# A decoder layer on one core: the order of three pieces of work in the attention part

**Profiler page.** One profiled execution on the slowest core, in us unless ns is written; L12 is line 12 of the kernel. 1 busy time (PEld: TensorE's weight loads), 2 busy tenths in 40 slices (PEclk: granted clock), 3 DMA queues, 4 the chain that ended last, 5 costly groups with the idle time before them and its releaser, 6 DMA issues.

```text
span 2106.8 us, 45591 instructions
## 1 busy us (share of the span) xinstructions
PE 1981.4 (94%) x15488; PEld 1614.9 (77%) x15488; DVE 1610.5 (76%) x5784; ACT 928.2 (44%) x3481; POOL 772.3 (37%) x879
## 2 busy tenths in 40 slices
PE   5799999999999998989999999999998999999899
PEld 4688888878778876868888887888886677777687
DVE  4777777777777776667777777777777799999887
ACT  3445455444445444445545555545544222222333
POOL 2244433333333333322323333223232455555454
PEclk8999999999999999999999999999999999999999
DMA  5127311111111122111112111111104542323243
GB/s 187 57 74 147 93 52 52 51 61 51 51 52 52 61 87 75 41 61 51 51 51 75 68 51 52 51 52 51 61 31 148 150 120 89 88 88 88 96 141 121
DMA packets 71545, 162.25 MB, mean 77 GB/s; under 512 B 6657, under 2 KB 15233, under 8 KB 71185
## 3 DMA queue, kind: packets, MB, share of 16 engines
q1 hardware_dynamic: 62864, 142.54, 20.2%
q0 software_dynamic: 3840, 8.39, 2.2%
q10 hardware_dynamic: 4608, 8.39, 1.1%
HBM read 108.96 MB, written 50.41 MB: 76 GB/s over the span
## 4 chain that ended last, share of the span: by engine, by line
PE 69%; DVE 20%; issue 4%; ACT 4%; POOL 2%; DVEq 0%; DMA 0%; ACTq 0%; POOLq 0%
PE banks L504 16%; PE banks L564 14%; PE banks L519 9%; PE banks L1093 8%; PE banks L543 7%; PE banks L497 4%; PE banks L1299 4%; PE banks L529 4%; ACT pr L636 3%; DVE pr L840 2%; DVE m L816 2%; DVE terms L1125 2%; POOL xb L752 2%; DVE pr L857 2%; DVE banks L1139 1%
## 5 line engine op out<-in xcount | busy, mean ns | idle before, releaser
L636 ACT ACTIVATE pr<-pr,mx 128x128 f32<-128x128 f32 x1024 | 399.0, 391 | 446.8 <-DVE mx L840 446.8
L710 POOL TENSOR_TENSOR m<-m,rope_sb 128x512 f32<-128x512 f32 x160 | 207.6, 1297 | 517.3 <-ACT m L623 517.3
L504 PE MATMUL banks<-xTh,wh 128*128 128x256 f32 x1280 | 379.5, 296 | 6.3 <-DVE xTl L800 4.0
L504 PE MATMUL banks<-xTl,wh 128*128 128x256 f32 x1280 | 365.4, 285 | 0.0
L504 PE MATMUL banks<-xTh,wl 128*128 128x256 f32 x1280 | 364.7, 285 | 0.0
L1093 PE MATMUL banks<-kv,tap 128*128 128x288 f32 x1280 | 323.9, 410 | 12.7 <-DVE res L1149 10.8
L1093 PEld LDWEIGHTS banks<-kv,tap 128*128 128x128 f32 x1280 | 238.1, 190 | 98.1 <-issue 36.5
L504 PEld LDWEIGHTS banks<-xTh,wh 128*128 128x128 f32 x1280 | 249.0, 194 | 9.1 <-issue 4.0
L504 PEld LDWEIGHTS banks<-xTl,wh 128*128 128x128 f32 x1280 | 249.3, 195 | 0.0
L504 PEld LDWEIGHTS banks<-xTh,wl 128*128 128x128 f32 x1280 | 248.6, 194 | 0.0
L857 DVE TENSOR_SCALAR pr<-pr,rden 128x128 f32<-128x128 f32 x1024 | 240.4, 298 | 9.1
(11 more groups left out here) (108 smaller groups left out, 3791.5 us busy)
## 6 DMA issues: line engine op xcount, KB each, us to landing
tap<-padded_taps SPq DMA_DIRECT2D x64, 256.0 KB, 3.4
kk<-in_ctxt SPq DMA_DIRECT2D x64, 192.0 KB, 3.5
x_in<-in_x SPq DMA_DIRECT2D x16, 512.0 KB, 3.8
xt_split<-xTh SPq DMA_DIRECT2D x16, 512.0 KB, 2.7
xt_split<-xTl SPq DMA_DIRECT2D x16, 512.0 KB, 4.1
xb<-in_x SPq DMA_DIRECT2D x16, 512.0 KB, 4.6
factors<-in_factors POOLq DMA_DIRECT2D x8, 1024.0 KB, 8.6
x_part_rows<-x SPq DMA_DIRECT2D x16, 512.0 KB, 3.1
```

What stands on the lines that cost most here:

```text
L504: last = pe.matmul(wP[:, h * T:(h + 1) * T], w[:, n, c, h * P:(h + 1) * P], a[:, s, c, :], start=(c == 0 and i == 0), stop=(c == KD - 1 an ...
L636: act.activation(pr[:, s, a, cols], pr[:, s, a, cols], ACT.Exp, bias=mx[:, s, i:i + 1], scale=-1.0, accum_out=ac[:, s, i:i + 1])
L710: pool.tensor_tensor(m2[:, s], m2[:, s], rope_sb[:, 1 if i == 0 else 0, 1:3], ALU.mult).then_inc(sin_ready, 1)
```

**Timings so far.**

- time, median of 3 runs: 2103.28 us (2103.21 to 2108.77)
- the profiled execution's own time, and its span: 2108.62 us, 2106.8 us
- TensorE busy: 1981.4 us, 94%
- VectorE busy: 1610.5 us, 76%
- ScalarE busy: 928.2 us, 44%
- GpSimd busy: 772.3 us, 37%
- TensorE busy from 120 to 900 us (first half): 748.15 of 780 us, granted clock 0.99
- TensorE busy from 1000 to 1660 us (second half): 634.32 of 660 us, granted clock 1.00
- TensorE busy from 30 to 60 us (first round): 20.72 of 30 us, granted clock 0.79
- VectorE's residual sum (L888) waiting for GpSimd's L752: 37.2 us in 15 times
- GpSimd idle before the sink operation (L727) ahead of L752, window of rows 1: 4.70 us
- VectorE's scaling by 1/sum (L857, four of 128x128): 0.88 us; 1.92 us in one record beside GpSimd's L710
- VectorE idle before its low-part subtractions (L806) of the output weights, two records of the first round: 1.55 and 2.41 us
- GpSimd, one 128x1024 f32 operation (L1047): 2257 ns
- chain that ended last: TensorE 69%, VectorE 20%, issue 4%, ScalarE 4%, GpSimd 2%

**Reference program.**

```python
x = x + attention(layernorm(x), qkv_w, qkv_b, out_w, out_b, sinks)    # x: 16 x 256 x 512
x = x + xattn(ctx, ctx, layernorm(x), ssm_kernel, D, 8)               # long convolution per channel
x = x + ffn(layernorm(x), factors, bias)                              # sum of 8 factors, one product

def attention(x, ...):            # 32 query heads, 8 key/value heads, head size 64
    q, k, v = split(x @ qkv_w.T + qkv_b)
    q, k = rope(q), rope(k)
    logits = q @ k.T / 8          # causal, sliding window of 128; masked to -inf
    m = max(logits)
    e = exp(logits - m)
    w = e / (sum(e) + exp(sinks - m))
    return (w @ v) @ out_w.T + out_b
```

**Modification.** Three pieces of work are reordered or handed over. GpSimd's sum of `xb` and the output bias stands ahead of the sink operation of its step instead of at the step's end. In the second half the `x1` transposes on TensorE stand behind the scores and the values of their step, and their copy on ScalarE behind that of the values' high part. In the first round the low parts of the four output weight tiles are made by GpSimd instead of VectorE.

```diff
--- before.py
+++ after.py
@@ -578,14 +578,14 @@
                         unit(y, p, n)
                     if x_next(y, p, j):
                         x_transposes(y.window(p) + 1, p % 4 - 1)
-                    elif x1_here(y, p, j):
-                        x1_transposes(y.window(p) - 3, p % 4 - 1,
-                                      (QM + 1) * 2 * B if y.drain else (QM + 1) * y.window(p) + 1 + p % 4)
                     if j == 0 and y.here(p, 2):
                         scores(y, p)
                     u, jj = (p - 4, 1) if j == 0 else (p - 3, 0)
                     if y.here(u, 0):
                         pv(y, u, jj)
+                    if x1_here(y, p, j):
+                        x1_transposes(y.window(p) - 3, p % 4 - 1,
+                                      (QM + 1) * 2 * B if y.drain else (QM + 1) * y.window(p) + 1 + p % 4)
                     for s in parts_of(y, p, j):
                         out_projection(y, p, s)
         bodies(body)
@@ -673,11 +673,11 @@
                         bent(y, p, rope_index(n))
                     if x_next(y, p, j):
                         x_high(y.window(p) + 1, (p // 4 + 1) % 2, p % 4 - 1, y.m + p // 4)
-                    elif x1_here(y, p, j):
-                        x1_evac(y.window(p) - 3, p % 4 - 1)
                     u, jj = (p - 4, 1) if j == 0 else (p - 3, 0)
                     if y.here(u, 0):
                         o_high(y, u, jj)
+                    if x1_here(y, p, j):
+                        x1_evac(y.window(p) - 3, p % 4 - 1)
                     if y.here(p, 2):
                         exps(y, p, j)
                     for i, n in split_now(y, p, j):
@@ -729,28 +729,37 @@
 
         power(veps, rstd, ve_ready, rstd_ready, 1)
 
+        def split_low(i, n):
+            src, _, _ = raw_of(i)
+            pool.wait_ge(lo_done, i)
+            pool.wait_ge(hi_done, i + 1)
+            pool.tensor_tensor(placed(n, wl, wol), src, placed(n, wh, woh).bitcast(F32), ALU.subtract).then_inc(lo_done, 1)
+
         def body(y):
             for p in range(8):
                 for j in range(2):
                     n = unit_of(p, j)
                     if n is not None and n != V_UNIT and not y.drain:
                         rotate(y, p, rope_index(n))
+                    if p % 4 == 1 and j == 0 and not y.first and not late(y, 2, p):
+
+                        pool.wait_ge(xb_landed, 16 * (y.window(p) - 1))
+                        for t in range(NT):
+                            last = pool.tensor_tensor(xb[:, t, :], xb[:, t, :], bo_sb[:], ALU.add)
+                        last.then_inc(xb_ready, 1)
                     if y.here(p, 2):
                         if y.first and p == 2 and j == 0:
                             pool.wait_ge(c_in, 16 * NCONST)
                         sinks_shifted(y, p, j)
+                    for i, n in split_now(y, p, j):
+                        if y.first and n >= NU:
+                            split_low(i, n)
                     if y.first and p == 0 and j == 0:
                         power(veps, rstd, ve_ready, rstd_ready, 2)
                     if p % 4 == 3 and j == 0 and x_after(y, p):
                         power(veps, rstd, ve_ready, rstd_ready, y.window(p) + 3)
                     if p % 4 == 0 and j == 0 and late(y, 3, p):
                         power(ve2, rs2, ve2_ready, rs2_ready, y.window(p) - 3 - B + 1)
-                    if p % 4 == 1 and j == 0 and not y.first and not late(y, 2, p):
-
-                        pool.wait_ge(xb_landed, 16 * (y.window(p) - 1))
-                        for t in range(NT):
-                            last = pool.tensor_tensor(xb[:, t, :], xb[:, t, :], bo_sb[:], ALU.add)
-                        last.then_inc(xb_ready, 1)
                 if y.number == 1:
                     if p > 0:
                         pool.wait_ge(f_in, 16 * p)
@@ -952,7 +961,8 @@
                     if sl in (1, 2) and late(y, 3, p):
                         ln2_end(y.window(p) - 3, sl - 1)
                     for i, n in split_now(y, p, j):
-                        split_low(i, n)
+                        if not (y.first and n >= NU):
+                            split_low(i, n)
                 if y.drain and p >= 4:
                     mix.factors_low(dve, p - 4)
         bodies(body)
```

**Outcome.** The edit saved 1.7% of the run time.

| | before | after |
|---|---|---|
| time, median | 2103.54 us of 4 (2103.21 to 2108.77) | 2068.48 us of 4 (2067.24 to 2068.88) |
| ratio, 95% interval | 1 | 0.9827 (0.981 to 0.9844) |
| profiled execution's own time, and span | 2108.62 us, 2106.8 us | 2068.88 us, 2067.1 us |
| TensorE, VectorE, GpSimd busy | 1981.4, 1610.5, 772.3 us | 1963.5, 1609.0, 781.9 us |

The kernel became 35.1 us faster; 24 were forecast.

The account below looks back on a forecast made before the run. The prediction took TensorE to bound the attention part, its few first-half gaps ending on VectorE. It summed 17 + 3 + 5 = 25 us off 2103.3 us to 2079 us, with a range of 2068 to 2093 us.

Parts of the forecast that it names:

- The first term: First half: GpSimd's sum put first in its step saves about 1.15 us a window, 15 times: 17 us.
- The sum may slow a VectorE scaling, at a place with slack: First half: the moved sum may slow a VectorE scaling by up to 1 us, where there is slack.
- the strongest way to a slower kernel: Earlier sum overlaps VectorE's scaling, 1 us hits TensorE every window, second half loses 0.6 us a window: about 2112 us.
- The second term: Second half: moved transposes gain 0.77 us, lose 0.6 us two steps later; net 0.2 us a window, 15 times: 3 us.
- The third term: First round: VectorE loses four subtractions of 1.22 us and the waits before them; gain 5 us, an estimate.

**Why the kernel became faster, and where the forecast went wrong.**

The direction was right; the size was not: 24 us were forecast, 35.1 us were measured (2103.54 to 2068.48 us), which is the fast end of the stated range of 2068 to 2093 us. The three terms were 17, 3 and 5 us. Their sum of 25 us gives 2078 us; the forecast said 2079. The steps that failed are the sizes of the first two terms, measured alone 4.7 and 6.3 us above their forecasts.

The main cause is the sum of residual rows and output bias on GpSimd in the first half. It used to start only after the step's sink operation, and VectorE stood 2.48 us for it in 15 windows (37.2 us in all). In 13 of them the stall went on to TensorE, the engine that bounds this part. With the sum alone put first in its step the kernel took 2084.57 us against 2106.28 us, 21.7 us less of the 35.

**The first term, the sum: 17 us forecast, 21.7 us measured.** The prediction put it as "about 1.15 us a window goes, 15 times: 17 us". The cause was named rightly; the price of a window and the number of windows were not, and one link was not seen. The forecast read the two idle times that VectorE's stall leaves on TensorE (0.76 us ahead of the probability transposes, 0.59 us ahead of the scores) and took 0.20 us off for a wait that would stay: 1.15 us a window. The traces show 1.73 us in a whole window. The 0.20 us did not stay, and behind the first idle time the next transposes also came 0.30 us later than they follow in an unbroken run (0.74 us against 0.44 us from start to start): this stall cost more than the idle time in brackets (0.76 + 0.30 + 0.59 = 1.65 us; the last 0.08 us is open). The 1.73 us were won in eleven windows in a row, 19.0 us, and not in 15: in two more a DMA issue on GpSimd spoiled the gain, and in the last two TensorE had not stood ahead of its transposes. The low price and the high count partly made up for each other.

The link that was not seen is a second delay of VectorE. Freed late, it ran its scaling beside a rotation of GpSimd, in 1.92 us instead of 0.88 us, in just those 13 windows in which TensorE stood 0.71 to 0.78 us. In the two windows in which VectorE waited 2.48 us too, but scaled in 0.88 us, the transposes had no idle time before them. From the rows of the window at 282 us, without these 1.04 us the transposes could have started 0.28 us before TensorE was free for them. So the idle time ahead of the transposes came of both delays together; this is read from the trace of before, and no run tests it.

The rest is in part clock. In some windows before, the scores right behind the stall took 2.84 us instead of 1.59 us, at a granted clock of 0.76 over 7 us, so partly at 1.2 GHz; the same work after, without the stall, had 1.00. The trace before has three such drops between 120 and 700 us, those of the two kernels that keep the stalls (only the weights' low parts moved, only the transposes moved) four and two, and the five traces without the ordinary windows' stalls none, their clock being 1.00 from 120 to 700 us. The later two in the trace before cost 1.65 us each. A number of drops that differs between executions would fit that the kernel before scatters (2103.21 to 2108.77 us) and the one after hardly does (2067.24 to 2068.88 us), but this is argued only: the other executions have no trace.

**"The sum may slow a VectorE scaling, at a place with slack": true of the ordinary windows only.** The scaling stretched from 0.88 to 1.65 us beside the sum. With no sum at all (the output bias left out there) the kernel was 7.3 us faster than with the sum moved (2077.26 against 2084.57 us). In ordinary windows the stretch costs 0.13 us net. In the two windows in which GpSimd issues a DMA just before, VectorE was held until the sum ended (in the second a 128x4 operation took 2.87 us instead of 0.16 us), TensorE waited 1 us again, and little was gained: the half window that ended at 183 us took 24.35 us with the sum moved, 24.21 us before and 21.64 us without it. By the traces these two windows make 4.6 us and the eleven ordinary ones 1.4 us of the 7.3 us; the rest stood ahead of the first sum or is open. The prediction had named a scaling slowed by 1 us and felt by TensorE in every window as the strongest way to a slower kernel; it came in two. The Trainium skill ("SBUF — State Buffer", section "Who interferes with whom") says that a VectorE instruction in a 2-port mode (which a tensor_scalar, as the scaling is, can enter), or one with two inputs in SBUF, and a GpSimd instruction that reads SBUF block each other wholly, the one that is issued first keeping the shared ports. The trace agrees for the ordinary window, where the sum's two additions end about 265.1 and 266.35 us, the 128x4 addition at 265.12 us, and the scaling, which starts at 265.37 us, at 267.02 us, 0.67 us behind the second. Why the small addition stood for both additions behind the DMA issue, and in an ordinary window for the first alone, is open.

**The second term, the transposes: 3 us forecast, 9.3 us measured alone.** The structure was right: moving the first transposes wins (0.88 us a window; 0.77 forecast) and moving the second loses. The loss was forecast at 0.6 us, the length of the transposes' row, and is 0.38 us by the distance between residual sums. Ahead of the scores the transposes cost nothing: without them the scores wait 0.42 us for the minima and start 1.01 us behind the probability transposes, as they do with them. Net 0.5 us instead of 0.2 us a window. The row that stood for the scores' wait ahead of the change (0.20 us) was not typical: between 950 and 1600 us the kernel before had only two such waits, 0.6 us together. In addition the last round won about 2 us, which the forecast did not look at. The loss is shown: with only the second transposes put back ahead of the scores the kernel took 2060.8 us against 2067.66 us, 6.9 us faster than with all of the change.

**The third term, the low weights on GpSimd: 5 us forecast, 4.3 us measured alone** (2101.99 against 2106.28 us). The direction and the size came out, the size by some luck, since it was an estimate without a working. GpSimd took 2.46 us for each instead of VectorE's 1.22 us, but VectorE also lost its waits for ScalarE. The first residual sum came 8.2 us earlier in the trace, and 5.1 us of that were left at the last one: this execution had one half-clock stretch more than that of before, and 1.2 us went where the halves of the heads change.

The parts add up, within intervals of about 3 us on each: 21.7, 9.3 and 4.3 us make 35.3 us.

**What to carry to other kernels.**

A job of an otherwise idle engine belongs ahead of that engine's next wait, not behind it, if its input is there; but look at what the other engine does in its new place, and move it clear of DMA issues by the same engine. When a wait is to be covered by reordering, judge each instance by itself: work that stands in a gap which the next instruction has anyway is free there and costs its length elsewhere. Take a stall's price from the length of a whole period and its count from all windows, not from the idle time of one row; and look at what the delayed engine then runs beside, as a second delay may be what carries the first to the engine that bounds.

**What the runs showed of the hardware.**

Idle times of 0.76 and 0.59 us close together on a TensorE that is otherwise busy were at times followed by a stretch at the lower of its two clock levels (scores 2.84 us instead of 1.59 us), at 3 of 13 such places in one trace, and between 120 and 700 us in no trace of the kernels that lack these stalls. A GpSimd addition of two 128x512 pieces took 2.51 us as a rule and, just behind a DMA issue on the same engine, 3.03 to 3.05 us in one window of each of four traces; a VectorE addition of 128x4 elements that started 0.2 us behind it then took 2.85 to 2.87 us instead of 0.16 us. A VectorE scaling of four 128x128 pieces took 0.88 us alone, 1.65 us beside such an addition and 1.92 us beside a GpSimd operation of 128x512.
